# The first three units of the experts' up products moved into the attention's last two slots, more PSUM banks for the out products there, and a reordered start

## The diff under test

Units 0 and 1 of the experts' up products, with their silu and gate, are taken in slot 129, and unit 2 in slot 130; every later slot begins three units further on, so the last has five. The out products of slots 128 to 130 are spread over free PSUM banks, and wait for these banks alone. At the start, the moments of the first group are taken in two halves, ScalarE normalises the first two sequences and VectorE the last two, the transposes wait for the identity's load alone, the fourth weight tile is split before slot 0, and in slots 0 to 2 the second query product has a bank of its own. The counts of a few semaphores follow.

```diff
 LAST_SLOT = SLOTS + GROUPS
+AHEAD = {STEPS + 1: 2, STEPS + 2: 1}
...
 def units_before(n):
-    return E * max(0, n - SLOTS)
+    return sum(many for slot, many in AHEAD.items() if slot < n) + E * max(0, n - SLOTS)
...
-consts_loaded, x_loaded, kv_loaded = sem("consts_loaded"), sem("x_loaded"), sem("kv_loaded")
+def query_bank(t, side):
+    return ps_out if side == 1 and t.n < 3 else ps_q
+def out_bank(n, b):
+    if n < STEPS:
+        return ps_out
+    if n == STEPS:
+        return (ps_out, ps_big[0], ps_out, ps_big[1])[b]
+    if n == STEPS + 1:
+        return (ps_out, ps_out, ps_big[0], ps_big[2])[b]
+    return (ps_out, ps_s[0], ps_s[1], ps_out)[b]
+ident_loaded, consts_loaded, x_loaded, kv_loaded = sem("ident_loaded"), sem("consts_loaded"), sem("x_loaded"), sem("kv_loaded")
 first_x_loaded = [sem(f"first_x_loaded{b}") for b in range(GB)]
...
         sp.dma_start(wq_raw[:, side, 1], wq[side]).then_inc(wq_loaded[side], 16)
-    sp.dma_start(ident[:], ident_in).then_inc(consts_loaded, 16)
+    sp.dma_start(ident[:], ident_in).then_inc(ident_loaded, 16)
     for side in range(2):
...
     def deviations(g):
...
-        pool.wait_ge(var_done, g + 1)
+        pool.wait_ge(var_done, g)
         at_least(pool, scales_stored, 16 * (g - 1))
...
         nc.gpsimd.tensor_tensor(kvt[:, 0], kvt[:, 0], kvt[:, 1], ALU.add).then_inc(kvt_roped, 1)
+    def first_deviations(half):
+        pool.wait_ge(first_var, half + 1)
+        rows = slice(2 * half, 2 * half + 2)
+        nc.gpsimd.tensor_tensor(rstd[:, rows], var_eps[:, rows, 0], minus_half[:, rows], ALU.pow).then_inc(first_rstd, 1)
...
             add_turned_halves(t.n - 1, 1, 2)
-        if t.splits(0):
+        if t.splits(0) and t.n > 0:
             split_lo(t.p, 3)
...
-    deviations(0)
+    first_deviations(0)
+    first_deviations(1)
     pool.wait_ge(xn_ready, 2)
-    for i in range(3):
+    for i in range(4):
         split_lo(0, i)
-    pool.wait_ge(consts_loaded, 48)
+    pool.wait_ge(consts_loaded, 32)
     rotate_context(0)
...
     def first_x_norm(b):
-        act.wait_ge(shift_ready, 1)
+        act.wait_ge(first_shift, 1)
         nc.scalar.activation(xn[:, b], xn[:, b], ACT.Identity, bias=shift[:, b:b + 1], scale=rstd[:, b:b + 1]).then_inc(xn_shifted, 1)
...
     def take_q(t, side):
...
         at_least(act, big_done, 2 * QT * (t.n - 1) + QT * (side + 1))
-        nc.scalar.activation(q_hi[:, side], ps_q[:], ACT.Copy).then_inc(q_hi_done, 1)
+        nc.scalar.activation(q_hi[:, side], query_bank(t, side)[:], ACT.Copy).then_inc(q_hi_done, 1)
...
             take_q(t, 0)
-        if t.splits(0):
+        if t.splits(0) and n > 0:
             split_hi(p, 3)
...
             exponentials(t, 1)
+        if n == STEPS + 1:
+            silu_of(0)
+        if n == STEPS + 2:
+            silu_of(2)
         middle_part(t)
...
             take_ctx(t, 1)
-    for i in range(2):
-        split_hi(0, i)
+        if n == STEPS + 1:
+            silu_of(1)
+    for b in range(2):
+        first_x_norm(b)
+    split_hi(0, 0)
+    for b in range(2):
+        x_hi(0, b, (ps_rows, ps_s[0], ps_s[1], ps_out)[b])
+    split_hi(0, 1)
     for b in range(2, GB):
-        first_x_norm(b)
-    for b in range(GB):
         x_hi(0, b, (ps_rows, ps_s[0], ps_s[1], ps_out)[b])
     split_hi(0, 2)
+    split_hi(0, 3)
     act.wait_ge(kr_loaded, 16)
...
     def group_moments(g):
         dve.wait_ge(stats_done, GB * (g + 1))
-        moments_of(nc, dve, stats, halves, mean, spread, var_eps, moment_part, var_done, g)
-    def row_norm(g, b):
-        dve.wait_ge(rstd_done, g + 1)
+        moments_of(nc, dve, stats, halves, mean, spread, var_eps, moment_part, var_done, g - 1)
+    def first_moments(half):
+        dve.wait_ge(stats_done, 2 * half + 2)
+        rows = slice(2 * half, 2 * half + 2)
+        moments_of(nc, dve, stats[:, rows], halves[:, rows], mean[:, rows], spread[:, rows], var_eps[:, rows],
+                   first_part, first_var, half)
+    def first_shift_of():
+        dve.wait_ge(first_rstd, 1)
+        nc.vector.scalar_tensor_tensor(shift[:, 0:2], mean[:, 0:2, 0], -1.0, rstd[:, 0:2], ALU.mult, ALU.mult).then_inc(first_shift, 1)
+    def row_norm(b):
+        dve.wait_ge(first_rstd, 2)
         nc.vector.tensor_scalar(xn[:, b], xn[:, b], mean[:, b], rstd[:, b:b + 1],
...
     def shift_of(g):
-        dve.wait_ge(rstd_done, g + 1)
+        dve.wait_ge(rstd_done, g)
         nc.vector.scalar_tensor_tensor(shift, mean[:, :, 0], -1.0, rstd, ALU.mult, ALU.mult).then_inc(shift_ready, 1)
...
     def rest_of_q(t, side):
         dve.wait_ge(q_hi_done, 2 * t.n + side + 1)
-        nc.vector.tensor_tensor(q_lo[:, side], ps_q[:], q_hi[:, side].bitcast(fp32),
+        nc.vector.tensor_tensor(q_lo[:, side], query_bank(t, side)[:], q_hi[:, side].bitcast(fp32),
                                 ALU.subtract).then_inc(q_lo_done, 1)
...
         dve.wait_ge(out_done, GB * (t.n - 3) + b + 1)
-        nc.vector.tensor_tensor(acc[:, b], ps_out[:], acc[:, b], ALU.add).then_inc(acc_added, 1)
+        nc.vector.tensor_tensor(acc[:, b], out_bank(t.n, b)[:], acc[:, b], ALU.add).then_inc(acc_added, 1)
...
         add_out(t, 3)
+        if n == STEPS + 1:
+            gate(0)
+        if n == STEPS + 2:
+            gate(2)
         if p == 0 and t.has_group():
...
             rest_of_ctx(t, 1)
+        if n == STEPS + 1:
+            gate(1)
         behind_context(t)
...
-    for b in range(GB):
+    for b in range(2):
         row_stats(0, b)
-    group_moments(0)
-    shift_of(0)
-    for b in range(2):
-        row_norm(0, b)
+    first_moments(0)
+    row_stats(0, 2)
+    first_shift_of()
+    row_stats(0, 3)
+    first_moments(1)
+    for b in range(2, GB):
+        row_norm(b)
     for b in range(GB):
         x_lo(0, b, (ps_rows, ps_s[0], ps_s[1], ps_out)[b])
-    dve.wait_ge(consts_loaded, 48)
+    dve.wait_ge(consts_loaded, 32)
     over_slots(dve, slot)
...
     def x_transposes(g, b, bank):
         if b < 2:
-            pe.wait_ge(xn_ready, b + 1)
+            pe.wait_ge(xn_shifted, b + 1)
         else:
-            pe.wait_ge(xn_shifted, b - 1)
+            pe.wait_ge(xn_ready, b - 1)
         for k in range(KT):
...
             at_least(pe, q_r_ready, t.n - 1)
+        elif t.n >= 3:
+            pe.wait_ge(q_lo_done, 2 * t.n + 1)
         else:
-            pe.wait_ge(q_lo_done, 2 * t.n + 1)
+            at_least(pe, q_lo_done, 2 * t.n)
         tile = [slice(k * K, (k + 1) * K) for k in range(KT)]
-        last = three_passes(ps_q[:], [((wq_ring[:, side, 0, tile[k]], wq_ring[:, side, 1, tile[k]]),
+        last = three_passes(query_bank(t, side)[:], [((wq_ring[:, side, 0, tile[k]], wq_ring[:, side, 1, tile[k]]),
                                        (xt_hi[:, t.g % 2, k].rearrange("p b s -> p (b s)"),
...
             pe.wait_ge(kvt_lo_done, t.g + 1)
-        pe.wait_ge(q_lo_done, 2 * t.n + (2 if t.runs(0) else 0))
+        pe.wait_ge(q_lo_done, 2 * t.n + (0 if not t.runs(0) else 1 if t.n < 3 else 2))
         pair = t.pair(1)
...
                 pe.wait_ge(v_loaded[parity], 16 * loads)
-        at_least(pe, acc_added, GB * m + b)
-        last = three_passes(ps_out[:], [((ctx_hi[:, b, side], ctx_lo[:, b, side]),
+        if t.n < STEPS:
+            if t.n == 3 and b == 0:
+                pe.wait_ge(q_lo_done, 2 * t.n)
+            at_least(pe, acc_added, GB * m + b)
+        elif t.n == STEPS:
+            if b == 1:
+                pe.wait_ge(rope_done, 2 * QT * STEPS - 1)
+            pe.wait_ge(acc_added, GB * m + (0, 0, 1, 1)[b])
+        elif t.n == STEPS + 1:
+            if b == 2:
+                pe.wait_ge(rope_done, 2 * QT * STEPS)
+            pe.wait_ge(acc_added, GB * m + (-1, 1, -2, 0)[b])
+        else:
+            pe.wait_ge(acc_added, GB * m + (-2, 0, 0, 1)[b])
+        last = three_passes(out_bank(t.n, b)[:], [((ctx_hi[:, b, side], ctx_lo[:, b, side]),
                                          (v_ring[:, parity, side, 0], v_ring[:, parity, side, 1])) for side in range(2)])
...
             pe.wait_ge(rope_done, 2 * QT * STEPS)
+            pe.wait_ge(acc_added, GB * (STEPS - 2) + (0, GB)[u])
         at_least(pe, gated_done, u - 1)
...
         query(t, 0)
+        if n == STEPS + 1:
+            up(0)
+        if n == STEPS + 2:
+            up(2)
         out_product(t, 0)
...
         beside_queries(t)
+        if n == STEPS + 1:
+            up(1)
         if t.runs(2):
...
-    pe.wait_ge(consts_loaded, 48)
+    pe.wait_ge(ident_loaded, 16)
     for b in range(GB):
```

More of the change, by code:

```diff
@@ L204, in layer_block @@
         shift_ready, xn_shifted = sem("shift_ready"), sem("xn_shifted")
+        first_part, first_var, first_rstd, first_shift = sem("first_part"), sem("first_var"), sem("first_rstd"), sem("first_shift")
         x_t_loaded, scales_stored, scales_loaded, scales_taken, x_scaled, x_normed, x_rest_done = (
@@ L371, in store_scales @@
             def store_scales(g):
-                sp.wait_ge(shift_ready, g + 1)
```

(1 more changed line is left out.)

## The program it belongs to

```python
x = x + attention(layernorm(x), ctx)      # x: 64 x 128 x 512, ctx: 64 x 128 x 128, float32
# for each head h:
#   q     = layernorm(x) @ Wq[h].T                    128 x 128
#   q_big = rope(q @ w_kc_q[h]);  q_r = q_big @ W_qr[h]
#   k_r   = rope(ctx) @ W_kr[h];  probs = softmax(q_r @ k_r.T)
#   ctx_h = probs @ rope(ctx);    out  += ctx_h @ (w_kc_kv[h].T @ Wo[h].T)
x = x + experts(layernorm(x))             # top 2 of 8, weights from a softmax of the two scores
# for each expert e, in bfloat16:
#   hidden = silu(y @ w1[e]) * (y @ w3[e]) * share[e];  out += hidden @ w2[e]
```

## Where the time went without the edit

| what | value |
|---|---|
| median of 3 runs | 3303.26 us |
| time of the profiled execution | 3303.91 us |
| its span | 3302.1 us |
| TensorE (PE) busy | 3262.7 us, 99% of the span |
| VectorE (DVE) busy | 2489.3 us, 75% |
| ScalarE (ACT) busy | 1265.5 us, 38% |
| GpSimd (POOL) busy | 1843.9 us, 56% |
| chain that ended last, share of PE | 95% |
| PE busy tenths, 40 slices | 7, then 9 in 37 of the other 39 and 8 in one |
| DMA | 581.47 MB, mean 176 GB/s |

### One profiled run, no edit

One profiled execution on the slowest core, in us unless ns is written; L12 is line 12 of the kernel. 1 busy time (PEld: TensorE's weight loads), 2 busy tenths in 40 slices (PEclk: granted clock), 3 DMA queues, 4 the chain that ended last, 5 costly groups with the idle time before them and its releaser, 6 DMA issues.

```text
span 3302.1 us, 47055 instructions
## 1 busy us (share of the span) xinstructions
PE 3262.7 (99%) x17056; PEld 2369.2 (72%) x17088; DVE 2489.3 (75%) x4454; ACT 1265.5 (38%) x3588; POOL 1843.9 (56%) x1547
## 2 busy tenths in 40 slices
PE   7999999999999999999999999999999999989999
PEld 4777777777777777777777777777777777764444
DVE  5778878787878878787878788787878787764443
ACT  3443434434343434343443434343433434342322
POOL 6755646464655555474646565564646464435444
PEclk8999999999999999999999999999999999999999
DMA  6557554545445454645454554535454544447664
GB/s 248 192 198 209 155 203 136 189 154 178 160 165 174 156 187 136 202 141 194 145 184 159 166 169 162 183 132 202 143 199 137 185 159 145 152 166 264 222 228 163
DMA packets 182407, 581.47 MB, mean 176 GB/s; under 512 B 18977, under 2 KB 33313, under 8 KB 161441
## 3 DMA queue, kind: packets, MB, share of 16 engines
q1 hardware_dynamic: 179872, 575.31, 51.1%
q0 software_dynamic: 2304, 3.15, 0.7%
HBM read 516.20 MB, written 68.48 MB: 177 GB/s over the span
## 4 chain that ended last, share of the span: by engine, by line
PE 95%; DVE 1%; DMA 1%; POOL 1%; ACT 1%; SPq 0%; issue 0%; POOLq 0%
PE ps_q L1245 10%; PE ps_q L1161 8%; PE ps_q L1162 8%; PE ps_q L1163 8%; PE ps_out L1161 7%; PE ps_out L1163 7%; PE ps_out L1162 7%; PE ps_big L1161 5%; PE ps_big L1162 5%; PE ps_big L1163 5%; PE ps_big L1375 5%; PE ps_s L1262 4%; PE ps_s L1269 3%; PE ps_s L1161 2%; PE ps_s L1389 2%; PE ps_s L1163 2%
## 5 line engine op out<-in xcount | busy, mean ns | idle before, releaser
L598 POOL TENSOR_TENSOR rot<-rot,turned 128x512 f32<-128x512 f32 x768 | 979.9, 1290 | 1134.9 <-DVE turned L1070 978.4
L1034 DVE TENSOR_TENSOR acc<-ps_out,acc 128x512 f32<-128x512 f32 x512 | 354.0, 691 | 175.3 <-PE ps_out L1163 161.9
L771 ACT ACTIVATE q_hi<-ps_q 128x512 fp32r<-128x512 f32 x256 | 153.1, 598 | 759.0 <-PE ps_q L1163 759.0
L776 ACT ACTIVATE probs<-ps_s,neg_max 128x128 f32<-128x128 f32 x1024 | 360.5, 370 | 176.7 <-DVE neg_max L1038 176.7
L1161 PE MATMUL ps_out<-v_ring,ctx_hi 128*128 128x512 f32 x1024 | 412.6, 403 | 7.6 <-DVE acc L1034 5.1
L1161 PE MATMUL ps_q<-xt_hi,wq_ring 128*128 128x512 f32 x1024 | 400.3, 391 | 5.0 <-DVE q_lo L1013 3.5
L1163 PE MATMUL ps_out<-v_ring,ctx_lo 128*128 128x512 f32 x1024 | 400.3, 391 | 0.0
L1162 PE MATMUL ps_out<-v_ring,ctx_hi 128*128 128x512 f32 x1024 | 399.8, 390 | 0.0
L1162 PE MATMUL ps_q<-xt_lo,wq_ring 128*128 128x512 f32 x1024 | 399.6, 390 | 0.0
L1163 PE MATMUL ps_q<-xt_hi,wq_ring 128*128 128x512 f32 x1024 | 399.3, 390 | 0.0
L1013 DVE TENSOR_TENSOR q_lo<-ps_q,q_hi 128x512 fp32r<-128x512 f32 x256 | 177.1, 692 | 266.5 <-ACT q_hi L771 266.5
(11 more groups left out here) (145 smaller groups left out, 6568.5 us busy)
## 6 DMA issues: line engine op xcount, KB each, us to landing
wq_ring<-wq_split SPq DMA_DIRECT2D x240, 512.0 KB, 3.3
v_ring<-v_split SPq DMA_DIRECT2D x120, 1024.0 KB, 4.8
kcq_ring<-kcq_split SPq DMA_DIRECT2D x240, 384.0 KB, 3.0
wide<-weight_rows SPq DMA_DIRECT2D x16, 2048.0 KB, 8.7
acc<-x_dram SPq DMA_DIRECT2D x32, 512.0 KB, 4.0
attended<-acc SPq DMA_DIRECT2D x32, 512.0 KB, 5.1
y<-attended SPq DMA_DIRECT2D x16, 1024.0 KB, 6.1
kept<-attended SPq DMA_DIRECT2D x16, 1024.0 KB, 11.5
```

The source lines that it names most:

```text
L598: nc.gpsimd.tensor_tensor(rot[:, at, j], rot[:, at, j], turned[:, j], ALU.add).then_inc(rot_sum, 1)
L776: last = nc.scalar.activation(probs[:, side, b], ps_s[side][:, b * P:(b + 1) * P], ACT.Exp, bias=neg_max[:, side, b:b + 1], accum_out=row_ ...
L1034: nc.vector.tensor_tensor(acc[:, b], ps_out[:], acc[:, b], ALU.add).then_inc(acc_added, 1)
```

## Forecast, written ahead of the run

TensorE was taken to bound the kernel, with idle time at full clock to win at the end. End 8 us plus start 3 us: 3303.3 less 11 is 3292.3 us, 8 in 10 between 3288.5 and 3297.

## Measured

About level: a run takes 0.18% less time than it did.

The changed kernel takes 3295.87 us, the median of 19 runs (3293.71 to 3301.98), against 3301.88 us before (19 runs, 3300.47 to 3303.71). The ratio is 0.9982, with a 95% interval from 0.9975 to 0.9988: 6.0 us less.

The account below looks back on a forecast made before the run.

Parts of the forecast that it names:

- The end, 8 us forecast: Slots 129 and 130: three units moved into TensorE's idle time and more banks for the out products make the end 8 us less.
- The wait of 1.68 us: In front of slot 129's first out product: one unit of 1.7 us fits this TensorE wait almost exactly.
- 5.1 us for the units: Three units of up matmuls, 1.7 us each, leave the full stretch for slots where TensorE is idle for 7.2 us.
- 3 for the banks: At the end, other banks free the out products from VectorE's adds, worth about 3 us more.
- The clock is at its full level there, so idle time is all there is to win: Slots 129 and 130: TensorE, busy 18.52 of 25.70 us, runs at full clock, so only its idle time can be won.
- The start, 3 us forecast: First query product, second expansion and slots 1 and 2 together: 3 us won, between 1 and 6.
- The first query product: At the start: begins some 2.5 to 3 us before 16.14, and the 1.58 us wait for q_lo goes.
- The turned context's load: At the start: moves by only about 1.4 us, limiting the second expansion, whose third part needs rope queued behind that context.
- Something was expected from slots 1 and 2: Slots 1 and 2: an unsized gain that helps bring the start to 3 us.
- The rival, that the second group's loads stall TensorE: Experts' second group, asked for about 8 us sooner, stalls TensorE; with the lower clock, about 3305 us; slower had chance 0.02.
- its other half, a lower clock for longer at the start: Longer idle at the start keeps the clock lower for longer; with the stall, both gains are given back, about 3305 us.

## Afterwards

### Why the prediction was right and where it was wrong

The main cause of the measured 6.0 us is the end of the attention. With the end's changes alone the kernel took 3295.44 us against 3302.27, ratio 0.9979 (0.9970 to 0.9988); with the start's changes alone 3302.68, ratio 1.0000 (0.9990 to 1.0009). What it wins is TensorE's waiting in slots 129 and 130: 25.70 us held 18.52 us of work before, and after the change 22.70 us hold 21.97 us, with three units of the experts in it.

**The end, 8 us forecast.** In the first pair of traces it held. From slot 128's scores to VectorE's first add of a down product it took 59.89 us before and 51.70 after, and what follows took 320.3 and 320.2 us. The wait of 1.68 us for the context in front of slot 129's first out product was filled by one unit. The medians are only 6.0 us apart. A lower clock in part of the executions can account for up to 1.7 us of the difference, but how often it falls isn't known, and the rest is within the spread of the executions; this stays open.

**The parts of it, 5.1 us for the units and 3 for the banks.** With the banks and without the units the stretch took 57.26 us, with a low clock in it. The changed kernel with the same low clock took 53.39, so the units gave 3.9 us beside the banks; by medians it is 3.0 (3298.43 without the units, 3295.44 with the end's changes alone), within the intervals. With one bank and no units it was 59.89, so the banks gave 2.6 us, or 4.3 with the 1.7 us added that the low clock cost. The units without the banks were not run, so this is the split in one order only. With the out products of slot 128 back in one bank the stretch took 51.72 us, so all of the banks' part comes from slots 129 and 130. The sum was better than its terms: one was forecast 1.2 us too high and the other 1.3 too low, and that they cancel is luck.

**"The clock is at its full level there, so idle time is all there is to win".** This step failed, in two ways. First, more than the idle time was won: it shrank by 6.5 us (7.2 to 0.7), and the stretch by 8.2. The same work of slots 129 and 130 had TensorE busy for 18.52 us before and for some 16.9 after, an estimate from 21.97 less three units of 1.7. Matmuls that are listed as 0.39 us long start 0.23 us apart while nothing is waited for, and a wait takes that overlap away, which would account for the difference. Second, the clock. It was full in the trace of before, where the waits were short and spread out. The banks of slot 128 gathered them into one of about 1.8 us ahead of the transposes, since these wait for the probabilities in either case. In one of two traces of the changed kernel the clock stood at 0.72 of full from 2928 to 2934 us, at 0.50 from 2930 to 2933, and twelve matmuls took 4.49 instead of 2.79 us. The Trainium skill, in "TensorE: Matmul & The Clock Gate", section "What's actually happening", says that a gate passes all or half of the clock's pulses by how busy TensorE has been of late, that is 2.4 or 1.2 GHz. The traces agree: the time of those matmuls lies between the two levels because the low stretch covered only part of them. With slot 128 back in one bank the stretch took 51.72 us, so leaving its banks out cost nothing. The clock fell there in three of five traces with that gathered wait and in none of three without it, which is too few to call the wait the cause. Why it falls in one execution and not in the next was not tried.

**The start, 3 us forecast and 0 measured.** This term was the one most off, although the chain that limits it had been named. Its three steps:

- The first query product was to come 2.5 to 3 us earlier. It came 2.6 us earlier (13.57 against 16.14).
- The turned context's load was said to move by 1.4 us, and with it the end of slot 0. Its issue moved by 1.6 us (20.81 to 19.23), its landing did not: GpSimd began on it at 26.06 before and 26.17 after. The DMA engines were busy all the time from 16 to 25 us in both traces (share 1.04, 401 and 402 GB/s). The Trainium skill, in "DMA: Bandwidth & Descriptors", section "Where 436 GB/s comes from", puts what the ports of a core's on-chip memory carry at 435 GB/s at most; this trace comes close to that with its 402. The same loads, issued closer together, landed no sooner. VectorE took the rest of the turned context ahead of the next part of the rope, so TensorE waited 7.53 us in one piece, and the third part of the second expansion started at 33.88 against 33.67.
- Something was expected from slots 1 and 2. There the 4.5 us of waiting for q_lo turned into 3.6 us of waiting for the probabilities.

With the rest of the turned context moved behind the rope, the wait of 7.53 us shrank to 0.30, but 5.05 us came up at the next query product for the rest of its weight tile, and the kernel took 3294.05 us (ratio 0.9973, 0.9962 to 0.9984), against 0.9982 for the change, with intervals that overlap. So VectorE's order held slot 0. The load of the second pair's weight tile held slot 1: ScalarE could begin to split it at 29.12 us, against 28.78 before the change and 29.29 after it.

**The range.** It was 3288.5 to 3297 and held the measured 3295.87, by 1.1 us and helped by its width. But the likeliest time was 3.6 us too low: the forecast counted 11 us where 6.0 came. It also started from 3303.3 us, while the longer series of before has a median of 3301.88; this hid 1.4 us of the miss. Faster by over 0.2% had a chance of 0.87, and within 0.2% one of 0.11; the measured gain is 0.18%, just short of the bound between them, so what came is the outcome that was given 0.11. The rival, that the second group's loads stall TensorE, didn't come about: the experts' part kept its 320 us. Nor did its other half, a lower clock for longer at the start: from 31 to 37 us it was 0.51 before and 0.50 after, and from 62 to 74 us 0.59 and 0.72.

### What to carry to other kernels

Work that waits for nothing is best put exactly where TensorE waits, and what it wins is then set by the waiting that it covers, not by the work moved; in this kernel three units of 1.7 us each, 5.1 us in all, made the stretch 3.9 us shorter. Where the next product waits for another chain in any case, freeing TensorE from short waits gains nothing: 51.72 us with them and 51.70 without. Whether gathering them into one longer wait lowers the clock is suspected here and not shown. At the start of a kernel, follow the chain of every engine to the product that matters, and count a load's landing rather than its issue.

### What the runs showed of the hardware

TensorE's granted clock fell behind a short wait: 1.79 us, with one of 0.34 us behind it, after the clock had been full from 80 to 2920 us, in windows of 20 us. In the 3 us before it TensorE was busy for 1.21 us. It did so in one trace of a kernel and not in the other, where the same waits stood at 1.78 and 0.34 us and TensorE was busy for 1.22 us of the same stretch. The twelve matmuls behind it took 1.7 us more. The three traces with the fall are those in which slot 128 began earliest (2918.75, 2919.54 and 2919.88 us); in the two without it began at 2920.07 and 2920.86. Five traces don't tell whether that matters.

The length of the waits alone doesn't decide it. With slot 128 in one bank the clock fell to 0.50 from 143 to 146 us, behind waits of 0.39 and 1.28 us. With the start's changes alone the same two waits took 1.57 and 1.19 us, and the clock stayed full.

One kernel's executions differ by some 3 us (3300.5 to 3303.7 in 19 runs before), and part of it comes with low-clock stretches at the start: with the same start, from 62 to 74 us the clock was 0.59 in the profile before and 0.86 in that of the end alone, and slot 128 came at 2921.92 and 2920.07. The window of the kernel before, and that of the end alone:

```profile
62.00:74.00 12.00, 8.72 (x21) 0.59 0.30 107
```

```profile
62.00:74.00 12.00, 9.33 (x40) 0.86 0.28 101
```

The number behind the count of matmuls is the granted clock. Another part arises where it is full: from the scores at about 105 us to those of slot 128 it took 2815.86 us in the first trace of the changed kernel (105.00 to 2920.86) and 2813.41 in the second (106.13 to 2919.54). So a difference of 1 or 2 us in where slot 128 comes need not be a gain of the start.

A load of 512 KB took 5.2 us to land when it was issued at 20.81 and 6.9 us when it was issued at 19.23, in the same saturated stretch.
